# Eight-sample conditional stack: where shared weights are split, how the LoRA product is computed, and the order of the last linear layers

**Profile.** How to read it: one execution, slowest core, us unless ns; L and a number is a source line. 1 busy time by engine, 2 the same in 40 slices (tenths; PEclk the granted TensorE clock), 3 DMA queues, 4 the chain that set the end, 5 groups by cost and what they waited for, 6 DMA issues and landing times.

```text
span 993.3 us, 11765 instructions
## 1 busy us (share of the span) xinstructions
PE 977.6 (98%) x4304; PEld 804.8 (81%) x4304; DVE 580.6 (58%) x819; ACT 447.3 (45%) x702; POOL 0.2 (0%) x4
## 2 busy tenths in 40 slices
PE   6999999999999999999999999999999999999997
PEld 5878778777888888888888888888888888888885
DVE  6887887665565545555655564555455645564554
ACT  3565655434444444444444444444344434443442
POOL 0000000000000000000000000000000000000000
PEclk9999999999999999999999999999999999999999
DMA  8532322111111211121211212111211121112000
GB/s 316 226 108 85 128 96 96 64 64 64 64 64 64 84 66 63 54 72 67 72 66 64 66 66 82 64 64 64 85 64 64 64 84 64 64 65 85 32 1 21
DMA packets 17414, 78.15 MB, mean 79 GB/s; under 512 B 3408, under 2 KB 3664, under 8 KB 17360
## 3 DMA queue, kind: packets, MB, share of 16 engines
q1 hardware_dynamic: 16928, 77.41, 22.4%
q10 hardware_dynamic: 432, 0.01, 0.0%
HBM read 73.23 MB, written 4.19 MB: 78 GB/s over the span
## 4 chain that ended last, share of the span: by engine, by line
PE 95%; DVE 3%; ACT 1%; issue 1%; DMA 0%; SPq 0%; ACTq 0%; DVEq 0%
PE ps_out L310 10%; PE ps_first L310 10%; PE ps_first L312 10%; PE ps_first L311 10%; PE ps_out L312 10%; PE ps_out L311 10%; PE ps_second L312 10%; PE ps_second L310 10%; PE ps_second L311 10%; PE ps_mix L310 1%; PE ps_mix L312 1%; PE ps_mix L311 1%; PE ps_mix L387 1%; DMA raw<-mix_w_in 0%; DVE hidden_lo L618 0%
## 5 line engine op out<-in xcount | busy, mean ns | idle before, releaser
L535 ACT ACTIVATE hidden_hi<-hidden 128x512 fp32r<-128x512 f32 x224 | 141.7, 632 | 338.7 <-DVE hidden L691 202.9
L618 DVE TENSOR_TENSOR hidden_lo<-hidden,hidden_hi 128x512 fp32r<-128x512 f32 x224 | 155.2, 693 | 156.5 <-ACT hidden_hi L535 156.5
L691 DVE SCALAR_TENSOR_TENSOR hidden<-ps_second,top_w,gated 128x512 f32<-128x512 f32 x128 | 96.1, 750 | 165.8 <-PE ps_second L312 164.9
L526 ACT ACTIVATE gated<-ps_first 128x512 f32<-128x512 f32 x192 | 114.9, 598 | 167.9 <-PE ps_first L312 167.9
L618 DVE TENSOR_TENSOR ring_lo<-raw,ring_hi 128x768 fp32r<-128x768 f32 x160 | 153.2, 958 | 6.1 <-ACT ring_hi L499 0.3
L499 ACT ACTIVATE ring_hi<-raw 128x768 fp32r<-128x768 f32 x160 | 133.1, 832 | 0.0
L310 PE MATMUL ps_first<-xs_hi,ring_hi 128*128 128x512 f32 x320 | 124.9, 390 | 1.7 <-DVE xs_lo L618 1.7
L310 PE MATMUL ps_out<-hidden_hi,ring_hi 128*128 128x512 f32 x320 | 124.8, 390 | 1.6 <-DVE x L672 1.6
L311 PE MATMUL ps_out<-hidden_lo,ring_hi 128*128 128x512 f32 x320 | 124.5, 389 | 0.0
L312 PE MATMUL ps_first<-xs_hi,ring_lo 128*128 128x512 f32 x320 | 124.5, 389 | 0.0
L312 PE MATMUL ps_out<-hidden_hi,ring_lo 128*128 128x512 f32 x320 | 124.5, 389 | 0.0
(11 more groups left out here) (74 smaller groups left out, 1217.2 us busy)
## 6 DMA issues: line engine op xcount, KB each, us to landing
raw<-geglu_w_in SPq DMA_DIRECT2D x64, 768.0 KB, 4.3
raw<-swiglu_w_in SPq DMA_DIRECT2D x16, 768.0 KB, 5.1
out<-x SPq DMA_DIRECT2D x7, 512.0 KB, 2.9
raw<-shared_w_in SPq DMA_DIRECT2D x4, 768.0 KB, 4.5
x<-x_in SPq DMA_DIRECT2D x1, 2560.0 KB, 13.6
raw<-mix_w_in SPq DMA_DIRECT2D x4, 512.0 KB, 5.9
x<-x_in SPq DMA_DIRECT2D x3, 512.0 KB, 9.8
out<-x SPq DMA_DIRECT2D x2, 256.0 KB, 2.0
```

Source lines behind the costliest of these rows:

```text
L526: act.activation(gated[:, j % 2, :], ps_first[:, j % 2, :], ACT.Gelu_apprx_tanh)\
L535: act.activation(hidden_hi[:, j % 2, :], hidden[:, j % 2, :], ACT.Copy).then_inc(hid_hi_done, 1)
L618: return dve.tensor_tensor(out_lo, whole, hi.bitcast(F32), ALU.subtract)
L691: last = dve.scalar_tensor_tensor(out=to, in0=second, scalar=top_w[:, b, k:k + 1], in1=gate, op0=ALU.mult, op1=ALU.mult)
```

**Starting point.**

| what | value |
|---|---|
| median of 3 runs | 995.14 us (994.28 to 995.63) |
| profiled execution | 995.1 us, span 993.3 us |
| PE busy | 977.6 us (98%), 4304 matmuls |
| VectorE / ScalarE busy | 580.6 us (58%) / 447.3 us (45%) |
| granted TensorE clock | 1.00 throughout |
| start to start of 18 matmuls (one tile), late GEGLU | 961.05 to 965.13 us, 4.08 us, so 0.227 us each |
| VectorE per tile: hidden, low part of hidden, low part of ring weights | 750, 693 and 958 ns |
| VectorE in one GEGLU sample's extras: scale LoRA, add base, split of the input | 0.61, 1.29, 1.3 us |
| ScalarE per tile: gate, high part of hidden, high part of ring weights | 598, 632 and 832 ns |
| shared weight load (768 KB), issue to landing | 4.5 us |
| output store of 512 KB / 256 KB, issue to landing | 2.9 us / 2.0 us |

**Computes.**

```python
x = x + cond_linear(x)      # per sample: x @ (sum_g y[b,g] * weight[g] * mask).T + bias
x = x + swiglu(x)           # expert argmax(cond[b]), hidden 512: silu(x@up + b) * (x@gate + b), then down
x = x + geglu(x)            # top-2 experts with weights w, plus a shared expert, hidden 1024 each:
                            # sum_k w_k * (gelu(x@g_k) * (x@u_k)) @ d_k  +  (gelu(x@g_s) * (x@u_s)) @ d_s
x = x + lora_linear(x)      # x @ W_base.T + b_base + 2 * sum_e cond[b,e] * (x @ A_e.T) @ B_e.T
# x is (8 samples, 512 tokens, 256 channels), fp32
```

**Patch.** The split of the shared tiles leaves the SwiGLU stage; in the first GEGLU sample the split of each stands two tiles ahead of its use, and loads 1 to 3 are issued after expert chunks 5 and 7 of that sample. The LoRA product uses three fp32r passes, with the operands split into `xm_*` and `wm_*`. The last linear layer of sample 6 leaves tile 4 of sample 7: its first half goes ahead of sample 7's last down product, its second half behind it. For the linear layer of sample 7 the operands get buffers of their own. The diff, cut:

```diff
         wm_hi = sb("wm_hi", [P, CT, DIM], F32R)
         wm_lo = sb("wm_lo", [P, CT, DIM], F32R)
+        wm_last_hi = sb("wm_last_hi", [P, CT, DIM], F32R)
+        wm_last_lo = sb("wm_last_lo", [P, CT, DIM], F32R)
         gated = sb("gated", [P, 2, TOKENS])
         hidden = sb("hidden", [P, 2, TOKENS])
...
@@ -166,6 +169,7 @@
         lora_b_scaled = mask[:, :, :]
         base = sb("base", [P, CT, DIM])
         lora_a = sb("lora_a", [P, DIM])
+        lora_a_hi, lora_a_lo = xm_hi[:, 0, 0:DIM], xm_lo[:, 0, 0:DIM]
         lora_b = sb("lora_b", [P, DIM])
...
@@ -274,7 +279,6 @@
             with sp.Fori(1, BATCH // 2) as pair:
                 load_swiglu(2 * pair, 0)
                 load_swiglu(2 * pair + 1, 1)
-                load_shared(pair)
             def load_geglu(b):
                 chunks = GEGLU_TILES // CHUNK
@@ -286,7 +290,12 @@
                         sp.wait_ge(ring_lo_done, own_no(GEGLU, b, CHUNK * (n + 1)) - CHUNK * RAW_SLOTS)
                         sp.dma_start(raw_chunk[:, n % RAW_SLOTS, :], geglu_w_in[e, q])\
                           .then_inc(raw_landed[n % RAW_SLOTS], 16)
-                        if n == 5 and not is_at(b, 0):
+                        if is_at(b, 0) and n == 5:
+                            load_shared(1)
+                        if is_at(b, 0) and n == 7:
+                            load_shared(2)
+                            load_shared(3)
+                        if n == 5 and not is_at(b, 0) and not is_at(b, LAST):
                             store(b - 1)
...
                 sp.dma_start(out[b], x[:, b]).then_inc(stored, 16)
             load_geglu(0)
-            with sp.Fori(1, BATCH) as b:
+            with sp.Fori(1, LAST) as b:
                 load_geglu(b)
+            load_geglu(LAST)
+            store(LAST - 1)
             for m in range(CT):
...
                 t = tile_no(layer, b, j)
                 if is_shared(layer, j):
-                    if is_at(b, 0) and j == 2:
-                        pe.wait_ge(shared_lo_done, GEGLU_TILES)
+                    if is_at(b, 0):
+                        pe.wait_ge(shared_lo_done, j // 3 + 1)
                 else:
...
                         last.then_inc(out_done, 1)
                 last.then_inc(down_done, 1)
+            def mixed_half(layer, b, m):
+                n = sample_no(layer, b)
+                if layer == GEGLU and is_at(b, LAST):
+                    w_hi, w_lo = wm_last_hi, wm_last_lo
+                    x_hi, x_lo = xs_hi[:, 1 - LAST % 2], xs_lo[:, 1 - LAST % 2]
+                else:
+                    w_hi, w_lo = wm_hi, wm_lo
+                    x_hi, x_lo = xm_hi, xm_lo
+                pe.wait_ge(wm_lo_done, CT * n + m + 1)
+                wait(pe, mix_added, CT * n + m + 1 - CT)
+                for c in range(CT):
+                    if m == 0:
+                        pe.wait_ge(xm_lo_done, CT * n + c + 1)
+                    last = three_passes(ps_mix[:, m, :], w_hi[:, c, m * P:(m + 1) * P],
+                                        w_lo[:, c, m * P:(m + 1) * P], x_hi[:, c, :], x_lo[:, c, :],
+                                        start=c == 0, stop=c == CT - 1)
+                last.then_inc(mix_done, 1)
             def mixed_linear(layer, b):
-                n = sample_no(layer, b)
                 for m in range(CT):
-                    pe.wait_ge(wm_lo_done, CT * n + m + 1)
-                    wait(pe, mix_added, CT * n + m + 1 - CT)
-                    for c in range(CT):
-                        if m == 0:
-                            pe.wait_ge(xm_lo_done, CT * n + c + 1)
-                        last = three_passes(ps_mix[:, m, :], wm_hi[:, c, m * P:(m + 1) * P],
-                                            wm_lo[:, c, m * P:(m + 1) * P], xm_hi[:, c, :], xm_lo[:, c, :],
-                                            start=c == 0, stop=c == CT - 1)
-                    last.then_inc(mix_done, 1)
+                    mixed_half(layer, b, m)
             def lora_pair(pair):
-                if pair == 0:
-                    pe.wait_ge(lora_landed, 16 * 3)
-                pe.wait_ge(lora_scaled, pair + 1)
+                pe.wait_ge(lora_lo_done, pair + 2)
                 pe.wait_ge(mix_added, CT * BATCH)
                 wait(pe, lora_ready, pair)
                 for c in range(CT):
-                    last = pe.matmul(ps_mix[:, c, :], lora_a[:, c * P:(c + 1) * P],
-                                     lora_b_scaled.rearrange("p c d -> p (c d)"), start=True, stop=True)
+                    columns = slice(c * P, (c + 1) * P)
+                    last = three_passes(ps_mix[:, c, :], lora_a_hi[:, columns], lora_a_lo[:, columns],
+                                        wm_hi[:, :, :].rearrange("p c d -> p (c d)"),
+                                        wm_lo[:, :, :].rearrange("p c d -> p (c d)"), start=True, stop=True)
                 last.then_inc(lora_made, 1)
             pe.wait_ge(mixer_ready, 1)
             quarter = DIM // GROUP // 4
@@ -414,14 +430,17 @@
                         hidden_products(*following)
                     if layer == SWIGLU and j == 1 and not is_at(b, LAST):
                         mixed_linear(0, b + 1)
-                    if layer == GEGLU and j == 4 and not is_at(b, 0):
+                    if layer == GEGLU and j == 4 and not is_at(b, 0) and not is_at(b, LAST):
                         mixed_linear(1, b - 1)
                     if layer == GEGLU and is_at(b, 0) and j % 3 == 2 and j // 3 < LORA_PAIRS:
                         lora_pair(j // 3)
+                    if layer == GEGLU and is_at(b, LAST) and j == TILES[GEGLU] - 1:
+                        mixed_half(1, LAST - 1, 0)
                     down_product(layer, b, j)
-            for_samples(lambda b, parity, pair: walk(SWIGLU, b, parity))
-            for_samples(lambda b, parity, pair: walk(GEGLU, b, parity))
+            for_samples(lambda b, parity: walk(SWIGLU, b, parity))
+            for_samples(lambda b, parity: walk(GEGLU, b, parity))
+            mixed_half(1, LAST - 1, 1)
             mixed_linear(1, LAST)
...
@@ -451,11 +469,15 @@
                 n = sample_no(layer, b)
-                wait(act, mix_done, CT * n)
+                to = wm_hi
+                if layer == GEGLU and is_at(b, LAST):
+                    to = wm_last_hi
+                else:
+                    wait(act, mix_done, CT * n)
                 if layer == 1 and is_at(b, 0):
                     act.wait_ge(lora_ready, LORA_PAIRS)
                 at = sample_register(b)
-                act.activation(wm_hi[:, :, :], own_w[:, :, at, :], ACT.Copy).then_inc(wm_hi_done, CT)
+                act.activation(to[:, :, :], own_w[:, :, at, :], ACT.Copy).then_inc(wm_hi_done, CT)
             def split_mix_x(layer, b):
...
                 if layer == 0:
                     act.wait_ge(x_landed[b if isinstance(b, int) and b < 3 else 3], 16)
-                wait(act, mix_done, CT * n)
+                to = xm_hi
+                if layer == GEGLU and is_at(b, LAST):
+                    to = xs_hi[:, 1 - LAST % 2]
+                else:
+                    wait(act, mix_done, CT * n)
                 for c in range(CT):
                     if layer == 1:
                         act.wait_ge(out_added, CT * sample_no(GEGLU, b) + c + 1)
                     at = sample_register(b)
-                    act.activation(xm_hi[:, c, :], x[:, at, c, :], ACT.Copy).then_inc(xm_hi_done, 1)
+                    act.activation(to[:, c, :], x[:, at, c, :], ACT.Copy).then_inc(xm_hi_done, 1)
             def split_input(layer, b, parity):
...
@@ -499,15 +525,11 @@
                 act.activation(ring_hi[:, s % RING, :], raw_chunk[:, slot, at:at + TILE_W], ACT.Copy)\
                    .then_inc(ring_hi_done, 1)
-            def split_shared(pair, half):
-                act.wait_ge(shared_landed, 16 * (pair + 1))
-                at = pair
-                if not isinstance(pair, int):
-                    act.reg_mov(shared_pair, pair)
-                    at = act.snap(shared_pair, min_val=0, max_val=GEGLU_TILES // CHUNK - 1)
-                tile = slice(half * TILE_W, (half + 1) * TILE_W)
-                act.activation(shared_hi[:, at, tile], raw_chunk[:, RAW_SLOTS, tile], ACT.Copy)\
+            def split_shared(t):
+                act.wait_ge(shared_landed, 16 * (t // CHUNK + 1))
+                tile = slice(t % CHUNK * TILE_W, (t % CHUNK + 1) * TILE_W)
+                act.activation(shared_hi[:, t // CHUNK, tile], raw_chunk[:, RAW_SLOTS, tile], ACT.Copy)\
                    .then_inc(shared_hi_done, 1)
...
@@ -534,7 +556,18 @@
                 wait(act, down_done, t - 1)
                 act.activation(hidden_hi[:, j % 2, :], hidden[:, j % 2, :], ACT.Copy).then_inc(hid_hi_done, 1)
-            def walk(layer, b, parity, pair):
+            def split_lora(pair):
+                if pair == 0:
+                    act.wait_ge(lora_landed, 16 * 3)
```

(67 more changed lines are left out.)

**Predicted.** TensorE, busy 98% of the span, was taken to bound the kernel. Shared split 2.2 + LoRA 1.4 + tail 2.1 - new waits 0.4 = 5.3 us less, so 989.8 us, range 988.4 to 992.0.

**After the run.** Change in run time: -0.77%.

The kernel took 987.29 us (median of 4 runs, 986.71 to 987.56) against 995.06 us before (4 runs, 994.28 to 995.63): 7.8 us less, a ratio of 0.9923 with a 95% interval of 0.991 to 0.9935. The change ran once more in the experiments and took 987.70 us beside 994.17 us, 6.5 us less, 0.9933 (0.9916 to 0.9949). The forecast was 989.8 us, with 988.4 as the lower end.

What follows compares the result with a forecast made beforehand.

Steps and rivals of the forecast that it cites:

- three sources: Gains on TensorE's stream: shared splits moved 2.2 us, LoRA product 1.4 us, tail 2.1 us net.
- The four waits: First down product after SwiGLU samples with shared splits: waits of 1.6 us go, plus 0.6 us of broken overlap, 2.2 us.
- The cause of the waits: Odd SwiGLU samples: two late VectorE splits of about 0.96 us each were taken to keep TensorE waiting.
- The LoRA product: A pair costs 1.71 us; six fp32r passes cost 1.36 us; four pairs give 1.4 us.
- The tail: Twelve matmuls, 2.7 us, leave the dense stream; 0.4 us delay and perhaps 0.2 us more cost leave net 2.1 us.
- The delay of the last down product: Tail: the first six moved matmuls overfill their gap and delay it from 983.78 to about 984.17, 0.4 us.
- the late store: Tail: VectorE's added half of sample 6 and its store, queued ahead of the last two, cost perhaps 0.2 us more.
- New waits in the first GEGLU sample: Added VectorE splitting mostly fits the slack of about 1.8 us; 0.4 us of waits allowed around tile 0 to 2.
- The second shared load: First GEGLU sample: shared loads are asked for some three tiles, 12 us, ahead and land in 4.5 us.

**Why the prediction was wrong in size and right in its three sources.**

The forecast of 989.8 us, 5.3 us less, had the right three sources and missed the size of each; the largest miss is the price of TensorE's four waits, and there the cause was also only half named. The kernel took 987.29 us, below the lower end of the range, 988.4. The main cause of the measured outcome is that TensorE, busy 98% of the span, lost matmul time and gaps at three sorts of place. By starts of matmuls: 2.9 us behind four SwiGLU samples, 1.6 us in the four LoRA products, 2.7 us of matmuls moved out of the dense stream with 0.2 us of it paid in the tail. Less the 0.2 us, that is 7.0 us. Run alone beside the kernel before (994.64 us), the moved shared splits took 991.82 us, the LoRA passes 993.03 us and the new tail 991.75 us.

- **The four waits: 2.2 us forecast, 2.9 us measured.** These are the waits for VectorE's addition at the first down product behind four SwiGLU samples. I priced each by its recorded idle time of TensorE, 0.3 to 0.6 us, and 0.16 us for the lost overlap. The price by starts was 0.69 us three times and 0.9 us once. Behind each pause the next step is slow as well, 0.31 us and not 0.23 (66.10 to 66.41 us), and at the first three places the same late queue also delivers the next ring weights late. The view of TensorE's matmul waits hides that, and the view of its weight loads in the kernel before has it, three times of 0.2 us:

```profile
PEld ps_first L310 <- DVE ring_lo L618: 0.7, 3, 0.2
```

- **The cause of the waits: VectorE alone was named, and that was a part of it.** The profile of the kernel before has four waits of TensorE for VectorE's addition, 1.6 us in all, and I took VectorE's extra subtractions of 0.96 us each as the cause. With the second subtraction of each pair cut to 128 columns, 1.1 us of 2.9 came back in the trace; with ScalarE's copy cut alone, 0.5 us; with both cut, 2.4 us (992.29 against 994.79 us). With the subtraction merely moved behind the addition the kernel got 1.4 us slower (996.03 against 994.64 us), as new waits for the ring's low part took the place of the old ones. The chain is this: ScalarE's copy of 0.83 us stands ahead of the gate of the next sample's first tile, VectorE's subtraction ahead of the product that takes the gate, and this product starts when the later of them is done. The addition that TensorE waits for stands behind that tile on VectorE's queue (65.21 us, behind the tile's low part at 64.60). At the fourth place ScalarE also loads a table for 1.28 us between its copy and the gate, so there its copy counts and VectorE's last subtraction does not. What both cuts leave there, 0.4 us, stays open as far as runs go; by the trace it lies with VectorE's subtraction for the first tile of the pair.

- **The LoRA product: 1.4 us forecast, 1.63 us measured**, 0.41 us for each. The two fp32 matmuls of a pair of samples are replaced by six fp32r passes. The 1.71 us that I gave the two ended at the second matmul behind them; the step stays at 0.23 to 0.24 us for some matmuls more before it is 0.227 us again. As four records that begin 0.43 us apart the two fp32 matmuls cost 1.72 us, six fp32r passes 1.36 us. The Trainium skill, "FP8 and Floating Point Precision", section "TensorE Precision Notes", gives true fp32 four passes through the array; the trace roughly agrees, since 0.86 us for one such matmul is 3.8 steps of 0.227 us.

- **The tail: 2.1 us forecast, 2.5 us measured.** Twelve matmuls of sample 6 moved from the dense stream into two gaps at the end. The delay of the last down product was 0.39 us as forecast (976.09 us, against 983.78 less the 8.08 us already gained, 975.70). But it does not reach the end in full: only the time by which VectorE starts the sum of the last sample later counts, 0.27 us, and 0.21 us by the first matmul of the last layer. A part of the delay is made good at once: before, TensorE's pause made the first step of that down product 0.34 us (983.78 to 984.12), and now it is 0.23 us. The 0.2 us for the late store was not there: from the start of the last addition to the end of the span there are 3.2 us in both traces (990.09 to 993.3, and 982.22 to 985.4).

- **New waits in the first GEGLU sample: 0.4 us forecast, none measured.** The slack there, from the end of a hidden tile's low part to the down product that reads it, is 1.74 us at an ordinary tile of both kernels. At tiles 0 to 2, for which I had allowed the waits, 1.61, 0.92 and 2.43 us are left with the change. Where a shared tile's split stands beside other extra work, the slack falls to between 0.92 and 1.04 us (tiles 1, 4, 7, 10 and 13); beside none, at tile 16, it stays 1.74 us. Its lowest is 0.54 us, one tile after the LoRA sum, where it had been 0.59 us. It never comes to nothing. The second shared load was asked for 11.8 us ahead of its use and landed in 4.9 us (190.50, 195.38 and 202.25 us), as forecast. The lowest case in the trace after, in which the part ends at 189.47 us and the down product starts at 190.01:

```profile
186.13 1.29 DVE L768 TENSOR_TENSOR own_w<-ps_mix,base 128x512 f32<-128x512 f32 x2 [1.63 <-PE ps_mix L323]
187.34 0.74 DVE L732 SCALAR_TENSOR_TENSOR hidden<-ps_second,top_w,gated 128x512 f32<-128x512 f32 x1
188.78 0.69 DVE L653 TENSOR_TENSOR hidden_lo<-hidden,hidden_hi 128x512 fp32r<-128x512 f32 x1 [0.70 <-ACT hidden_hi L557]
...
190.01 0.39 PE L321 MATMUL ps_out<-hidden_hi,ring_hi 128*128 128x512 f32 x1
```

- **The start: nothing forecast, 0.8 us in the first comparison, and chance.** In ten profiles of kernels whose code is alike up to that point, the first SwiGLU matmul stands between 20.95 and 22.44 us; at 21.18 the change's first profile was early, at 21.88 its second was not. In the first profile ten fewer of TensorE's first records ran at the slow step (17 and 27; the last section has it), about 1.0 us, while its first matmul began 0.15 us later. So the 7.8 us of the first comparison hold 0.8 us of luck, and 7.0 us is the better size. Without the luck the time would be about 988.0 us, still below the range, so it is the sizes that failed. The four misses, 0.7 + 0.2 + 0.4 + 0.4 = 1.7 us, are what lies between 5.3 and 7.0.

**What to carry to other kernels.**

A wait is worth what the starts of like instructions say, here 2.9 us for waits recorded as 1.6 us: look at the weight loads' waits as well as at the matmuls'. Where a row names the engine that came last, ask what that engine would have waited for next, since two queues in parallel must both be relieved before the time comes back. Work that must be done sometime is best put where each tile's slack is larger than the work, and a table of that slack, tile by tile, tells it before the kernel is changed.

**What the runs showed of the hardware that was not expected.**

TensorE's first records ran at one of two steps, and the moment of the change was another in each profile. A record here is one entry of the profile; a group of eight makes four of the small fp32 products at the start. In the kernel before, a group of eight records that began at 9.21 us still took 1.7 us to the next group (0.21 us a record), and the group at 12.23 us took 0.9 us (0.11 us a record); in the first profile of the change the group at 10.52 us already took 0.9 us. The granted clock reads 1.00 in all of these stretches, so the profile does not show what changed. In the ten profiles the last slow record begins between 9.12 and 11.97 us, and this moment sets where the rest of the kernel begins: with 15 slow records 15.17 us passed from TensorE's first matmul to the first SwiGLU one, with 27 it was 16.33 and 16.36 us, and the others stand in order between, at about 0.1 us a record. The two groups of before, then the first profile of the change:

```profile
9.21 1.92 PE L402 MATMUL ps_first<-mixer,raw 128*128 128x128 f32 x8
10.92 1.48 PE L402 MATMUL ps_second<-mixer,raw 128*128 128x128 f32 x8
12.23 1.06 PE L402 MATMUL ps_first<-mixer,raw 128*128 128x128 f32 x8
```

```profile
9.36 1.32 PE L418 MATMUL ps_first<-mixer,raw 128*128 128x128 f32 x8
10.52 1.06 PE L418 MATMUL ps_second<-mixer,raw 128*128 128x128 f32 x8
```

The Trainium skill, "TensorE: Matmul & The Clock Gate", Part 1 ("The HAM clock gate"), says that a kernel's first matmuls run at half the clock, and that the moment at which this ends varies from run to run. The steps here, one about twice the other, and their moment, another in each profile, agree with it. The granted clock shows neither, so that the clock is the cause is not shown here.
